# Attention kernel: who evacuates the relative-position corrections, and when the maxima are transposed

**Profiler page.** One profiled execution on the slowest core, in us unless ns is written; L12 is line 12 of the kernel. 1 busy time (PEld: TensorE's weight loads), 2 busy tenths in 40 slices (PEclk: granted clock), 3 DMA queues, 4 the chain that ended last, 5 costly groups with the idle time before them and its releaser, 6 DMA issues. The chain is left out here.

```text
span 2855.3 us, 56926 instructions
## 1 busy us (share of the span) xinstructions
PE 2579.4 (90%) x23558; PEld 1328.8 (47%) x23558; DVE 1874.6 (66%) x3909; ACT 1371.4 (48%) x2556; POOL 629.6 (22%) x1309
## 2 busy tenths in 40 slices
PE   7769999999998999999999999999999569999996
PEld 4334344444444454444435444443543346666665
DVE  5578878788787878778787877888784322222112
ACT  3313556465555646555564655565468113232221
POOL 4330321122132112213211221222123101102112
PEclk9857999999999999999999999999999879999998
DMA  4920100120020002002100200210000330002000
GB/s 124 198 76 5 34 20 2 24 42 2 6 41 21 2 14 51 1 2 42 23 2 13 52 2 2 39 27 2 9 2 1 73 104 15 8 8 74 1 15 15
DMA packets 116758, 85.07 MB, mean 30 GB/s; under 512 B 64462, under 2 KB 111922, under 8 KB 116498
## 3 DMA queue, kind: packets, MB, share of 16 engines
q1 hardware_dynamic: 116498, 81.43, 12.6%
HBM read 54.06 MB, written 26.90 MB: 28 GB/s over the span
## 5 line engine op out<-in xcount | busy, mean ns | idle before, releaser
L867 ACT ACTIVATE pr<-st_ps 128x512 f32<-128x512 f32 x2048 | 1097.7, 603 | 758.5 <-PE st_ps L765 407.6
L948 DVE TENSOR_REDUCE mx<-sc_ps 128x1 f32<-128x512 f32 x2048 | 1313.0, 684 | 181.8 <-PE sc_ps L697 138.0
L697 PE MATMUL sc_ps<-ks,qs 102*128 102x512 bf16 (+7 forms) x2432 | 808.1, 361 | 78.6 <-DVE bt L944 70.7
L917 POOL COPY pw<-pr 32x128 f32<-32x128 f32 (+2 forms) x1136 | 453.6, 399 | 1569.6 <-ACT pr L867 1510.3
L765 PE MATMUL st_ps<-qs,ks 102*128 102x512 bf16 (+7 forms) x2432 | 791.8, 355 | 0.3
L784 PE MATMUL o_ps<-pr,vs 128*17 128x512 f32 (+9 forms) x5120 | 597.1, 519 | 0.6 <-ACT pr L867 0.6
L765 PEld LDWEIGHTS st_ps<-qs,ks 102*128 102x128 bf16 (+1 forms) x2432 | 232.9, 99 | 468.0 <-ACT pr L867 222.3
L697 PEld LDWEIGHTS sc_ps<-ks,qs 102*128 102x128 bf16 (+1 forms) x2432 | 233.6, 99 | 356.4 <-DVE mx L948 113.9
L705 PE MATMUL sc_ps<-ident,bt 128*32 128x32 f32 (+3 forms) x6016 | 257.2, 250 | 0.0
L1301 PE MATMUL hp_ps<-x1t,w1s 128*128 128x512 f32 x512 | 234.1, 612 | 20.7 <-ACT hid L1360 13.7
L705 PEld LDWEIGHTS sc_ps<-ident,bt 128*32 128x32 f32 x6016 | 185.0, 112 | 137.4 <-issue 136.7
(11 more groups left out here) (156 smaller groups left out, 1267.0 us busy)
## 6 DMA issues: line engine op xcount, KB each, us to landing
qs<-q_parts SPq DMA_DIRECT2D x48, 256.0 KB, 4.1
ks<-k_parts SPq DMA_DIRECT2D x48, 256.0 KB
q_parts<-parts SPq DMA_DIRECT2D x32, 192.0 KB, 3.2
k_parts<-parts SPq DMA_DIRECT2D x32, 192.0 KB, 3.1
v_ones<-vst SPq DMA_DIRECT2D x8, 576.0 KB, 4.1
vs<-v_ones SPq DMA_DIRECT2D x8, 576.0 KB, 4.2
xn<-in_L_attn_hidden_states SPq DMA_DIRECT2D x8, 512.0 KB, 5.3
attended<-on SPq DMA_DIRECT2D x8, 512.0 KB, 5.1
```

Of the source, the lines that this page charges most:

```text
L697: mm = pe.matmul(sc[:, j % JOB_BANKS, a - lo:e - lo], qs[0:rows, buf, c, h, P * i:P * i + P], ks[0:rows, buf, h, a:e], start=fresh, stop=T ...
L867: act.activation(pr[:, s % RING, h, :], st[:, u % BANKS, :], ACT.Exp).then_inc(s_exp, 1)
L917: pool.tensor_copy(pw[dst:dst + k, :, :, q // EDGE % TPC, q // P], pr[src:src + k, s % RING, :, q - CH * c:q - CH * c + EDGE]).then_inc(s_ ...
L948: dve.tensor_reduce(mx[:, TPC * h + i, kc:kc + 1], bank, AX.X, ALU.max).then_inc(s_dtk, 1)
```

**Starting point.**

| profiled execution | value |
|---|---|
| time of that execution | 2857.13 us |
| span in the trace | 2855.3 us |
| mean granted TensorE clock | 0.939 of full |
| TensorE matmul busy | 2579.4 us (90%) |
| VectorE busy | 1874.6 us (66%) |
| ScalarE busy | 1371.4 us (48%) |
| GpSimd busy | 629.6 us (22%) |

**Task.**

```python
q, k, v = proj(Wq, bq), proj(Wk, bk), proj(Wv, bv)          # [B, H, S, HD]
idx = jnp.clip(pos[None, :] - pos[:, None], -20, 20) + 20
rk2, rv2 = rel_k[idx], rel_v[idx]
attn1 = jnp.einsum('bhqd,bhkd->bhqk', q, k)
attn2 = jnp.einsum('bhqd,qkd->bhqk', q, rk2)
attn = jax.nn.softmax((attn1 + attn2) / scale, axis=-1)
w1 = jnp.einsum('bhqk,bhkd->bhqd', attn, v)
w2 = jnp.einsum('bhqk,qkd->bhqd', attn, rv2)
out = (w1 + w2).transpose(0, 2, 1, 3).reshape(B, S, E) @ Wo.T + bo
```

**Modification.** Before, a "d" job was evacuated by one engine as a whole: jobs 0, 1, 3 and 5 of a half by ScalarE, jobs 2, 4, 6 and 7 by VectorE. After, ScalarE makes every copy into a tile's own columns (one copy for jobs 0 to 5, three for jobs 6 and 7), and VectorE makes the corner pieces that belong to the neighbouring tile: four small copies for each of jobs 0 and 1, and the four masked products of jobs 6 and 7 as before. So both engines read the bank in jobs 0, 1, 6 and 7, and TensorE waits for both before it writes there again. The "r" job moves from the end of step 11 to the end of step 12 of each chunk, and the three DMAs that carry its rows are issued one step later too; they are needed at the next chunk's first step.

```diff
--- before.py
+++ after.py
@@ -455,7 +455,6 @@
          [11, 0, 12, 1, 13, 2, 14, 3, 15, 4, 5, 6, 7, 8, 9, 10]]
 KSTEP = 16
 UNITS = P // KSTEP
-BY_ACT = (0, 1, 3, 5)
 TURNS = QT // TPC
 LEAD = 4
 
@@ -511,21 +510,29 @@
 
     r0 = KSTEP * k
     flat = bank.rearrange("p (r x) -> p x r", r=KSTEP)
-    src = bank.rearrange("p (r c h i) -> p c h i r", c=QC // 2, h=HG, i=TPC)
     here = QC // 2 * batch
     own = bt[:, here:here + QC // 2, :, :, :].rearrange("p c h i x -> p (c h i) x")[:, :, EDGE + r0:EDGE + r0 + KSTEP]
     if r0 < EDGE:
-        moves = [(own[0:3 * EDGE], flat[0:3 * EDGE])]
-        n = min(KSTEP, MR - r0)
-        for i in range(TPC):
-            first = 0 if i or batch else 1
-            c0, c1 = (here, here + QC // 2) if i else (here + first - 1, here + QC // 2 - 1)
-            moves.append((bt[3 * EDGE:P, c0:c1, :, (i - 1) % TPC, 5 * EDGE + r0:5 * EDGE + r0 + n],
-                          src[3 * EDGE:P, first:, :, i, 0:n]))
-        return moves
+        return [(own[0:3 * EDGE], flat[0:3 * EDGE])]
     if r0 < 3 * EDGE:
         return [(own, flat)]
     return [(own[0:EDGE], flat[EDGE:2 * EDGE]), (own[EDGE:2 * EDGE], flat[EDGE:2 * EDGE]), (own[HALF:P], flat[HALF:P])]
+
+
+def first_corner_moves(bt, bank, batch, k):
+
+
+    r0 = KSTEP * k
+    n = min(KSTEP, MR - r0)
+    src = bank.rearrange("p (r c h i) -> p c h i r", c=QC // 2, h=HG, i=TPC)
+    here = QC // 2 * batch
+    moves = []
+    for i in range(TPC):
+        first = 0 if i or batch else 1
+        c0, c1 = (here, here + QC // 2) if i else (here + first - 1, here + QC // 2 - 1)
+        moves.append((bt[3 * EDGE:P, c0:c1, :, (i - 1) % TPC, 5 * EDGE + r0:5 * EDGE + r0 + n],
+                      src[3 * EDGE:P, first:, :, i, 0:n]))
+    return moves
 
 
 def last_corner_moves(bt, bank, lower, batch, k):
@@ -573,7 +580,7 @@
         mine += flow[QC * t:QC * (t + 1)]
         if c == 0 and g and 1 <= i <= TURNS:
             mine.append(("w", g - 1, i - 1))
-        if n + 1 < NCH and i == QT - LEAD - 1:
+        if n + 1 < NCH and i == QT - LEAD:
             mine.append(("r", n + 1))
         if c == 0 and g and i in (5, 7, 9, 11):
             mine.append(("t", g - 1, (i - 5) // 2))
@@ -623,9 +630,12 @@
         before, steps, after = schedule()
         JOBS = before + [job for jobs in steps for job in jobs] + after
         NUMBER = {job: j for j, job in enumerate(JOBS)}
-        act_takes = lambda job: job[0] == "d" and job[3] in BY_ACT
+        act_takes = lambda job: job[0] == "d"
+        begins = lambda job: job[0] == "d" and KSTEP * job[3] < MR
+        ends = lambda job: job[0] == "d" and KSTEP * (job[3] + 1) > P - MR
+        dve_takes = lambda job: job[0] != "d" or begins(job) or ends(job)
         by_act = list(itertools.accumulate(int(act_takes(job)) for job in JOBS))
-        by_dve = list(itertools.accumulate(int(not act_takes(job)) for job in JOBS))
+        by_dve = list(itertools.accumulate(int(dve_takes(job)) for job in JOBS))
         bands = [4 if near(place(t)[2], place(t)[1]) else 0 for t in range(STEPS)]
         adds_before = [0] + list(itertools.accumulate(bands))
         copies_before = [0] + list(itertools.accumulate(len(band_copies(place(t)[2], place(t)[1])) for t in range(STEPS)))
@@ -658,7 +668,7 @@
                         sp.dma_start(dst, src).then_inc(sem, 16)
                     if i == QT - 1 and g:
                         store(g - 1)
-                    if i % QT == QT - LEAD and step // QT + 1 < NCH:
+                    if i % QT == QT - LEAD + 1 and step // QT + 1 < NCH:
                         rows(step // QT + 1)
             store(B * NG - 1)
             sp.wait_ge(s_out, 16 * B * NG)
@@ -749,7 +759,7 @@
                     free = j - JOB_BANKS
                     if act_takes(JOBS[free]):
                         pe.wait_ge(s_atk, by_act[free])
-                    else:
+                    if dve_takes(JOBS[free]):
                         pe.wait_ge(s_dtk, by_dve[free])
                 return run[JOBS[j][0]](JOBS[j], j)
 
@@ -931,15 +941,16 @@
 
             def take(j):
                 job = JOBS[j]
-                if act_takes(job):
+                if not dve_takes(job):
                     return
                 dve.wait_ge(s_job, j + 1)
                 bank = sc[:, j % JOB_BANKS, :]
                 if job[0] == "d":
                     _, g, batch, k = job
-                    for dst, src in correction_moves(bt, bank, batch, k):
-                        ins = dve.tensor_copy(dst, src)
-                    if KSTEP * (k + 1) > P - MR:
+                    if begins(job):
+                        for dst, src in first_corner_moves(bt, bank, batch, k):
+                            ins = dve.tensor_copy(dst, src)
+                    if ends(job):
                         for dst, src, mask in last_corner_moves(bt, bank, lower, batch, k):
                             ins = dve.tensor_tensor(dst, src, mask, ALU.mult)
                     ins.then_inc(s_dtk, 1)
```

**Forecast.** The prediction took TensorE to set the pace in attention, busy 469 of 500 us. From 2859 us it took 43 + 26 = 69 us, less a few us for the first group: 2793 us, range 2762 to 2835.

**After the run.** Change in run time: -3.6%.

The kernel after takes 2755.05 us (median of four, 2748.58 to 2758.02) against 2857.03 us before: ratio 0.9640, 95% interval 0.9619 to 0.9662, so about 102 us less. Its profiled execution spans 2756.2 us, 99.1 us less than the one before.

The account below looks back on a forecast made before the run.

Parts of the forecast that it names:

- So what counts is TensorE's own idle time: In attention, TensorE sets the pace, busy 469 of 500 us, so the gain was counted from its waits alone.
- The idle time: TensorE's waits for the last corrections and the split maxima: 43 + 26 = 69 us given back.
- the corrections: TensorE's 70.7 us of waits for VectorE's evacuation of jobs 6 and 7: about 40 to 45 us given back.
- The last correction job of a half group: Job 7, on which the next job waits at once: about 1.6 us of wait stays, 16 times, or 26 us.
- The job before it: Job 6: almost no wait stays, since two maxima jobs run first.
- The transposes of the maxima: One step later their 42.5 us of waits go; VectorE's late reductions give back 0.5 us per chunk, 16 us: 26 net.
- The corner copies of the first two jobs: Small copies of jobs 0 and 1 move to VectorE and cost nothing on the path.
- The fear that ScalarE's longer copies would hold up the exponentials: Three ScalarE copies delay exponentials 2 us in 32 jobs, VectorE cancels the transposes' gain: about 2880 us; slower had 0.07.
- The first group: Its corrections stand ahead of everything, so a few us come off the 69 us gain.

**Why the prediction had the direction right and the size wrong.**

The prediction was 2793 us with a range of 2762 to 2835; the kernel took 2755. It had summed 69 us of TensorE's idle time, less a few us. Attention runs in groups of four chunks (512 queries each) of 16 steps; chunks 0 and 2 of a group also compute the relative-key corrections, in eight jobs for each half group, the last two at the ends of steps 10 and 11.

**The main cause of the gain is idle time of TensorE in steps 11 and 12 of each chunk; the second is the clock behind that idle time, which the prediction left out.** By the two traces attention's idle time fell by 62.7 us (116.8 to 54.1). Another 29.8 us came from matmuls of steps 11 and 12 in the chunks with corrections, whose busy time fell from 175.2 to 145.4 us while the time at half clock (1.2 instead of 2.4 GHz) fell there from 130 to 47 us. 4.8 us came ahead of attention's first step, some 3 us are spread over the rest of attention, and what follows it took 1 us more.

- *"So what counts is TensorE's own idle time" is the step that failed.* In the kernel before TensorE waited 1.56, 1.48 and 2.66 us within about 11 us, and behind these waits equal matmuls started 0.43 us apart instead of 0.22. Filling these waits with products of zeros, and removing none of them, made the kernel before 38 us faster (2858.7 to 2821.0 us) and cut the half-clock time in attention from 139 to 5 us. The waits' own price was in the sum; that of the slow matmuls behind them was not.
- *The idle time came near its forecast, 62.7 us for 69, partly by luck, since two of its terms missed in opposite directions:* the corrections gave back less than forecast and the transposes more (both below).
- The Trainium skill's page "TensorE: Matmul & The Clock Gate" (section "A second HAM failure mode: psum-queue depth-cycling") tells of TensorE idling briefly between groups of matmuls, often enough that its clock swings between the two rates. The trace agrees: the waits in these steps were 0.3 to 3.2 us long, and the clock fell in all 15 pairs of them. The same page (section "HAM oscillation — how this bites in real kernels") prices the slow time at one half of it; an estimate by that page is 42 us for the 83 us less here, and the traces show 29.8. Part of the slow stretches is waiting, which the clock does not lengthen: 33 of the 130 us before and 3 of the 47 after. Half of what remains is 27 us.
- *How much of the gain is the clock's is settled only within bounds.* Its price, measured by filling the waits, is 38 us in the kernel before and 22 us in the kernel after (2755.1 to 2732.7). The difference of 15 us is what the change saved by it net; the traces book 30. Both can hold, since at full clock TensorE comes earlier to the waits that VectorE's pace ends, and since the filling was not cut to each wait exactly; neither reason was measured by itself. So the clock's share is 15 to 30 of the 102 us. Between the two filled kernels, whose clock stays up, the change is still worth 88 us (2821.0 to 2732.7).
- *The last correction job of a half group, expected to keep 1.6 us of wait:* right. Three ScalarE copies of 0.59 us left 1.71 to 1.90 us where VectorE's 2.8 us of work had left 2.66 to 3.16.
- *The job before it, expected to keep almost none:* wrong by 0.8 us, some 16 times, or 13 us. Before, TensorE waited 1.56 us for it, after 0.80. Two jobs that form scores for the row maxima run first, but with the scores between them they take only about 1.1 us at 0.22 us each, and the bank needs 1.8 us and the way there and back. Idle time for the last corrections fell from 70.7 us to 41.7, not to the 26 to 31 forecast.
- *The transposes of the maxima, expected to give 26 us net:* right in kind, too small in size. Their wait went from 42.5 us to 2.3. VectorE, still splitting the maxima while TensorE went on, gave back only 5.5 us, in 15 waits of 0.4 us, all in chunks without corrections; the forecast was 16. That is 35 us net. (The other 6.9 us of waits for VectorE's reductions lie elsewhere: 2.7 ahead of the first step, 4.2 in steps 5 and 6.) In chunks without corrections step 11 went from 4.92 to 3.11 us and step 12 from 3.13 to 3.71, at the median. Moving the transposes alone gained 29 us, and the split of the corrections alone 54; together they gained 102, because the move alone lengthens the time at half clock (139 to 153 us) and on top of the split it does not (62 to 58).
- *The corner copies of the first two jobs, expected to cost nothing on the path:* right. In steps 5 and 6, just behind them, TensorE waited 4.4 us in all, before 5.1. It waited for none of the DMAs that carry the maxima's rows.
- *The fear that ScalarE's longer copies would hold up the exponentials:* not borne out. ScalarE's exponentials waited 235 us for VectorE's additions instead of 343, and TensorE waited 0.6 us in all for an exponential ahead of the sums, before and after.
- *The first group, expected to cost a few us:* wrong in sign. Attention's first step began at 241.0 us instead of 245.8. Of these 4.8 us, 2.2 are the two waits for its corrections, which ScalarE and VectorE now share (7.8 to 5.6 us), and 0.5 is an earlier start of attention. The other 2 us go with less half-clock time there (72 to 51 us) and are not shown to be the change's own.

**What to carry to other kernels.**

A wait of TensorE of one or two us can be worth more than its length: look at the distance of equal matmuls behind the wait, and at the granted clock of that window, before adding up idle time. When several short waits lie within a few us of each other, price them together, as removing one alone may leave the clock as low as it was. Where an evacuation on the path can't be made shorter, sharing it between two engines by partitions is worth trying, and harmless extra matmuls in the wait show at once what the clock costs.

**What the hardware showed that I had not expected.**

- Products of zeros kept the clock up as other matmuls do: with 349 of them in attention the time at half clock fell from 139 to 5 us.
- Two waits of 0.80 and 1.71 us, 4.3 us of matmuls apart, still brought the clock to a half in the kernel after (the two steps' mean granted clock was 0.78, in the kernel before 0.74). It happened in 10 of 15 such places; in the other 5 the clock stayed up.
- The length of a wait alone did not tell what it costs. With only the transposes moved, one lone wait of 1.56 us in step 11 stood beside the fall to half clock in 14 of 15 chunks with corrections, while in the kernel before 15 lone waits of 1.48 us, in step 11 of the chunks without corrections, cost no half-clock time at all. The two waits differ by 0.08 us and by the work around them; which of the two sets them apart stays open.
- ScalarE and VectorE read one PSUM bank at the same time without slowing each other: ScalarE's 32-row copies took 587 to 588 ns beside VectorE's products (its other 32x512 copies, ahead of attention, take 586 but for one of 570), and these took 191 ns at the median against 190 before. They read different groups of 32 partitions. The Trainium skill's page "PSUM — Partial Sum Buffer" (section "PSUM bank collisions raise a hardware error") says that two engines may use one bank at once if they stay in different quadrants; the trace agrees.
